# Shared experts by groups of four batches, routing in two halves, and one power per batch in a fused two-layer transformer kernel

## The edit

- The shared experts work on four batches at once. A unit (one expert, one half of its 256 hidden features) has the weights stationary and 512 tokens moving, so its result is already turned and the transposes fall away. There are 16 units; four of them stand in the drain of the second attention.
- The routing is done in two halves. The steps for the first eight batches are spread over the batches of the second attention, and its 32 scatters wait only for that half.
- Each expert has a fixed region of 16 tiles in the grid, which now has 272 tiles. All of it is filled, from one SBUF row with the spare numbers in it; the 79 tiles are loaded from tile numbers that VectorE computes (`f_src`).
- In the first attention one addition and one power on GpSimd cover four values of three different batches, with one small product behind them, and the final normalisation moves from VectorE to ScalarE, at a lag of 8 batches instead of 6.
- The exponential of the router's logits is taken once for each half.

```diff
+NTILE = E * TMAX + E
...
+GB = 4
+UNITS = B // GB * SH * KC
+RING = 6
...
-                          f_fill.unsqueeze(1).to_broadcast([P, NSLOT, D])).then_inc(l_fill, 16)
-            sp.dma_start(grid[:, D:XW], a["spare"]).then_inc(l_fill, 16)
+            sp.dma_start(f_fill[:, D + E:XW], a["spare"]).then_inc(l_fill, 16)
...
+            sp.wait_ge(l_fill, 16 * 3)
+            sp.dma_start(grid.rearrange("(a p) w -> p a w", p=P),
+                          f_fill.unsqueeze(1).to_broadcast([P, NTILE, XW])).then_inc(l_fill, 16)
...
+                tile = sp.value_load(f_src[0:1, t.b:t.b + 1], min_val=0, max_val=NTILE - 1)
+                sp.dma_start(s_x[t.ring(SR)], grid_tiles[:, bass.ds(tile, 1), :].rearrange("p a w -> p (a w)"))\
+                    .then_inc(l_sx[t.ring(SR)], 16)
+
+            for b in range(HB):
+                store_shared(b)
+            sp.wait_ge(f_routed, 4)
+            for e in range(4, 7):
+                sp.dma_start(W[:, e, :], a["f_w"][e]).then_inc(l_w[1], 16)
+            for b in range(HB, B - 2):
+                store_shared(b)
+            sp.wait_ge(f_routed, 5)
+            for i in range(3):
+                sp.wait_ge(l_sc[i], 64 * ((B + 2 - i) // 3))
+            wait(sp, h_up, turn(3 * GB - 1), 1)
+            for i in range(SR):
+                load_slot(Slot(i, i, 0))
...
+            def a_power_(t):
+                if not t.peeled or t.b < B:
+                    wait(pool, a_sq, t, 2)
+                    wait(pool, a_relu, t, 2, back=2)
+                else:
+                    wait_end(pool, a_relu)
+                if not t.peeled or t.b < B + 4:
+                    wait(pool, a_osq, t, 1, back=4)
+                    wait(pool, a_y, t, 1, back=6)
+                else:
+                    wait_end(pool, a_y)
+                wait(pool, stats, t, 2, back=6)
+                wait(pool, normed, t, 1, back=8)
+                if t.peeled and t.b == 0:
+                    pool.wait_ge(a_ready, 1)
+                pool.tensor_tensor(a_var[t.p][:, 1:5], a_var[t.p][:, 1:5], eps, ALU.add).then_inc(a_pow.sem, 1)
+                wait(pool, a_pow, t, 1)
+                pool.tensor_tensor(a_pw[t.p][:, 1:5], a_var[t.p][:, 1:5], c("half"), ALU.pow).then_inc(a_pow.sem, 1)
+                wait(pool, a_pow, t, 2)
+                hold(pool)
+                pool.tensor_scalar(a_pw[t.p][:, 0:1], a_var[t.p][:, 0:1], a_pw[t.p][:, 1:2], -1.0,
+                                   ALU.mult, ALU.mult).then_inc(a_pow.sem, 1)
...
-            pool.wait_ge(f_routed, 2)
             for b in range(B):
+                if b % HB == 0:
+                    pool.wait_ge(f_routed, 2 + 2 * (b // HB))
...
+            def h_up_(t):
+                e, part, group = t.b % GB // KC, t.b % KC, t.b // GB
+                if t.b == 0:
+                    pe.wait_ge(l_w[0], 16 * 11)
+                    wait(pe, d_max.again(1), turn(B - 1), 2 * NQ)
+                wait(pe, f_xt, turn(GB * group + GB - 1), 1)
+                wait(pe, h_mul, t, 1, back=2)
+                for half in range(2):
+                    at = half * EF + part * P
+                    m = product(bank[3 + 2 * t.p + half][:].rearrange("p (a t) -> p a t", a=GB),
+                                [W[:, E + e, 2 * k * EF + at:2 * k * EF + at + P] for k in range(KC)],
+                                [f_xT[:, GB * group:GB * (group + 1), k, :] for k in range(KC)])
+                m.then_inc(h_up.sem, 1)
+
+            def h_down_(t):
+                group = t.b // GB
+                wait(pe, h_mul, turn(GB * group + GB - 1), 1)
+                if t.b == 0:
+                    wait(pe, d_y.again(1), turn(B - 1), 1)
+                if t.b == 1:
+                    pe.wait_ge(f_routed, 2)
+                wait(pe, h_yc, t, 1, back=2)
+                mine = slice(t.b % GB * P, (t.b % GB + 1) * P)
+                product(bank[(2, 7)[t.p]][:, 0:D], [g_a[(GB * group + k) % RING][:, mine] for k in range(SH * KC)],
+                        [W[:, E + k // KC, (4 + k % KC) * EF:(5 + k % KC) * EF] for k in range(SH * KC)])\
+                    .then_inc(h_dp.sem, 1)
+
+            def f_pos_(half):
+                flat = lambda v: v.rearrange("p b e -> p (b e)")
+                first, mine = HB * half, slice(HB * half, HB * (half + 1))
+                lower = flat(f_sum[0])[:, E * max(first - 1, 0):E * (first + HB - 1)]
+                o = f_places[half]
+                pe.wait_ge(l_fc, 32)
+                pe.wait_ge(f_routed, 1 + 2 * half)
+                if half == 0:
+                    wait(pe, d_pTc.again(1), turn(B - 1), NQ)
+                pe.matmul(o[:, 0:HB * E], fc("tri"), flat(f_sel[:, mine]), start=True, stop=False)
+                m = pe.matmul(o[:, E * (half == 0):HB * E], fc("ones"), lower, start=False, stop=True)
+                if half == 1:
+                    m = pe.matmul(o[:, HB * E:(HB + 1) * E], fc("ones"), f_sum[0][:, B - 1, :], start=True, stop=True)
+                m.then_inc(f_pos, 1)
...
+                last = lambda stage: None if n == 0 else stage
+                rounds.append([(d_pT_(0), 5), (d_proj_, 3), (d_back_, 6), (last(h_fill_(1)), 6), (d_pT_(1), 5),
+                               (d_scores_, 4), (d_atp_, 6), (c_scatter_ if n == 0 else None, 0),
+                               (last(h_fill_(2, 3)), 7), (last(f_turn_), 7), (d_pT_(2), 5), (d_v_, 3),
+                               (last(f_lg_), 7), (d_pT_(3), 5), (d_out_, 6), (last(f_first_pos_), 6), (d_turn_, 2),
+                               (d_pv_, 5), (last(h_fill_(0)), 5)])
...
-            def h_up_(t):
-                for e in range(SH):
-                    wait(pe, h_mul, t, e + 1, back=1)
-                    product(bank[2 + e][:], [f_xT[:, t.b, k, :] for k in range(KC)],
-                            [W[:, E + e, 2 * k * EF:2 * (k + 1) * EF] for k in range(KC)]).then_inc(h_up.sem, 1)
-
-            def h_turn_(t):
-                wait(pe, h_mul, t, 2)
-                wait(pe, h_ac, t, 1, back=2)
-                transposes(bank[4 + t.p], lambda k: f_a[0][:, k * P:(k + 1) * P], SH * KC, P).then_inc(h_ap.sem, 1)
-
-            def h_down_(t):
-                wait(pe, h_ac, t, 1)
-                wait(pe, h_yc, t, 1, back=2)
-                product(bank[6 + t.p][:, 0:D], [f_aT[t.p][:, k, :] for k in range(SH * KC)],
-                        [W[:, E + k // KC, (4 + k % KC) * EF:(5 + k % KC) * EF] for k in range(SH * KC)])\
-                    .then_inc(h_dp.sem, 1)
-
-            pe.wait_ge(l_w[0], 16 * 11)
-            for i in range(B + 2):
-                if i < B:
-                    h_up_(turn(i))
-                if 0 <= i - 1 < B:
-                    h_turn_(turn(i - 1))
-                if 0 <= i - 2 < B:
-                    h_down_(turn(i - 2))
-                if i == ROUTED_AFTER:
...
+            for u in range(GB, UNITS):
+                h_up_(turn(u))
+                if u % GB < 2:
+                    for b in (2 * (u % GB), 2 * (u % GB) + 1):
+                        h_down_(turn(GB * (u // GB - 1) + b))
+                if u == HB - 1:
+                    f_pos_(1)
+            for b in range(B - GB, B):
+                h_down_(turn(b))
...
+            def a_final_(t):
+                wait(act, a_pow, t, 3, back=-6)
+                act.activation(X[:, t.b, 0:D], y[t.p][:], ACT.Identity, scale=a_pw[t.p][:, 1:2],
+                               bias=a_pw[t.p][:, 0:1]).then_inc(normed.sem, 1)
+
+            pipelined(act, [(a_final_, 8), (a_osq_, 5), (a_fTc_, 3), (a_sq_, 1), (a_relu_, 2), (a_atc_, 4)])
...
+            def h_silu_(t):
+                wait(act, h_up, t, 1)
+                wait(act, h_mul, t, 1, back=2)
+                act.activation(g_h[t.p], bank[3 + 2 * t.p][:], ACT.Silu).then_inc(h_silu.sem, 1)
...
+            first_half = {8: lambda: f_groups_(0), 9: lambda: f_best_(0), 10: lambda: f_pick_(0, 0),
+                          11: lambda: f_pick_(0, 1), 12: lambda: f_pick_(0, 2), 13: lambda: f_pick_(0, 3),
+                          14: lambda: f_sums_(0), 15: lambda: f_weights_(0)}
+
+            def h_mul_(t):
+                wait(dve, h_silu, t, 1)
+                if t.b >= RING:
+                    wait(dve, h_dp, turn((t.b - RING) // GB * GB + GB - 1), 1)
+                dve.tensor_tensor(g_a[t.b % RING], g_h[t.p], bank[4 + 2 * t.p][:], ALU.mult).then_inc(h_mul.sem, 1)
...
+            f_place_(0)
             f_groups_(1)
...
+            ready(2)
+            f_best_(1)
+            ready(3)
+            f_pick_(1, 0)
+            ready(4, 0, 1)
+            f_pick_(1, 1)
+            ready(5, 2, 3)
+            f_pick_(1, 2)
+            ready(6)
+            f_pick_(1, 3)
+            ready(7)
+            f_sums_(1)
+            f_weights_(1)
+            ready(8, 4, 5)
+            f_place_(1)
```

(178 more changed lines are left out.)

181 lines of the change are left out of this document (48 added, 133 removed).

## The program it belongs to

```python
def _L1_ffn_ref(hidden_states, router_w, bias, gate_w, up_w, down_w, sh_gate_w, sh_up_w, sh_down_w):
    x = hidden_states.reshape(-1, D)
    topk_idx, tw = _route(x, router_w, bias)      # 4 of 16 experts for each token
    combine = (jax.nn.one_hot(topk_idx, E, dtype=tw.dtype) * tw[..., None]).sum(1)
    h = jnp.einsum('td,edf->etf', x, gate_w)
    u = jnp.einsum('td,edf->etf', x, up_w)
    y = jnp.einsum('etf,efd->etd', jax.nn.silu(h) * u, down_w)
    routed = jnp.einsum('etd,te->td', y, combine)
    sh = jax.nn.silu(x @ sh_gate_w) * (x @ sh_up_w) @ sh_down_w
    return (routed + sh).reshape(hidden_states.shape)
```

## The kernel as it stood

| What | Value |
|---|---|
| Time, median of 3 runs | 1013.03 us (1012.64 to 1014.21) |
| The profiled execution: its own time, its span | 1015.96 us, 1014.1 us |
| TensorE matmul busy | 883.9 us (87%) |
| VectorE busy | 579.2 us (57%) |
| ScalarE busy | 438.1 us (43%) |
| GpSimd busy | 432.5 us (43%) |
| Mean granted TensorE clock | 0.938 of full speed |

### Profiler output for the unedited kernel

The page is one execution under the profiler, slowest core; times in us unless marked ns, Lnnn a source line. Parts: engine busy times, 40 slices in busy tenths (PEclk is TensorE's granted clock), DMA queues, the critical chain, the costliest instruction groups (busy, mean ns, idle before and its releaser), DMA issues.

```text
span 1014.1 us, 19554 instructions
## 1 busy us (share of the span) xinstructions
PE 883.9 (87%) x5726; PEld 633.2 (62%) x5727; DVE 579.2 (57%) x1675; ACT 438.1 (43%) x1167; POOL 432.5 (43%) x603
## 2 busy tenths in 40 slices
PE   5888799677779999999999955899699999999970
PEld 2555599555658888888888743456455555555540
DVE  2889758664248999878777767722123333333325
ACT  1444355334137777767676731122122223322223
POOL 3799512103054555332322200377534455544453
PEclk9999899796879999999999977899899999999995
DMA  6620011997010000003232103163425555554547
GB/s 222 203 69 21 11 37 43 292 134 103 20 46 1 3 2 2 7 13 110 74 111 74 38 1 124 55 231 132 158 46 88 88 87 86 86 86 85 89 62 253
DMA packets 71788, 85.99 MB, mean 85 GB/s; under 512 B 18208, under 2 KB 63136, under 8 KB 71200
## 3 DMA queue, kind: packets, MB, share of 16 engines
q1 hardware_dynamic: 56544, 63.05, 24.3%
q0 software_dynamic: 14448, 19.34, 10.6%
q10 hardware_dynamic: 720, 2.63, 0.7%
HBM read 48.76 MB, written 36.97 MB: 85 GB/s over the span
## 4 chain that ended last, share of the span: by engine, by line
PE 68%; POOL 10%; DVE 10%; issue 5%; DMA 4%; ACT 2%; POOLq 0%; SPq 0%; DVEq 0%; ACTq 0%
PE bank L913 42%; PE bank L926 7%; POOL grid L868 6%; PE bank L1273 6%; PE bank L1259 3%; PE bank L1283 3%; DMA inT<-in_xT 2%; PE bank L1254 1%; POOL arena L787 1%; DMA const<-in_const 1%; DVE arena L2049 1%; DMA ys<-arena 1%; PE bank L1068 1%; POOL arena L782 1%; PE bank L905 1%
## 5 line engine op out<-in xcount | busy, mean ns | idle before, releaser
L913 PE MATMUL bank<-arena 128*128 (+7 forms) x1312 | 418.1, 459 | 17.7 <-ACT arena L1443 9.4
L913 PEld LDWEIGHTS bank<-arena 128*128 128x128 f32 (+1 forms) x1312 | 232.7, 197 | 122.7 <-issue 86.6
L878 POOL DMA_INDIRECT ys<-arena x79 | 122.6, 1552 | 137.3 <-DVE arena L2173 126.2
L926 PEld LDWEIGHTS bank<-const,arena 128*128 128x128 f32 x636 | 77.8, 142 | 89.4 <-issue 73.9
L926 PE MATMUL bank<-const,arena 128*128 128x128 f32 x636 | 104.3, 279 | 20.1 <-DVE arena L2062 10.3
L2165 DVE SCALAR_TENSOR_TENSOR arena<-arena,bank 128x256 f32<-128x256 f32 x79 | 38.0, 480 | 146.7 <-ACT arena L1637 146.7
L765 POOL TENSOR_TENSOR lr<-mv,const 128x1 f32<-128x1 f32 x64 | 12.1, 188 | 243.1 <-DVE mv L1681 243.1
L2049 DVE TENSOR_REDUCE arena<-bank 128x4 f32<-128x512 f32 x128 | 86.7, 677 | 38.4 <-PE bank L1259 38.4
L1637 ACT ACTIVATE arena<-bank 128x256 f32<-128x256 f32 x79 | 30.3, 383 | 174.6 <-PE bank L913 174.6
L913 PE MATMUL bank<-arena,inT 128*128 128x256 f32 (+1 forms) x256 | 86.1, 464 | 18.9 <-DMA inT<-in_xT 10.2
L1587 ACT ACTIVATE arena<-arena 128x512 f32<-128x512 f32 x128 | 81.1, 633 | 34.8 <-DVE arena L2052 34.4
(11 more groups left out here) (266 smaller groups left out, 1337.8 us busy)
## 6 DMA issues: line engine op xcount, KB each, us to landing
arena<-in_f_w SPq DMA_DIRECT2D x18, 768.0 KB, 4.7
arena<-grid SPq DMA_DIRECT2D x79, 137.0 KB, 2.2
grid<-arena SPq DMA_DIRECT2D x1, 10112.0 KB, 43.9
inT<-in_ctxT SPq DMA_DIRECT2D x32, 128.0 KB, 2.1
arena<-ys SPq DMA_DIRECT2D x8, 512.0 KB, 6.8
inT<-in_xT SPq DMA_DIRECT2D x16, 128.0 KB, 2.1
X<-in_x SPq DMA_DIRECT2D x1, 2048.0 KB, 8.4
arena<-in_c_w SPq DMA_DIRECT2D x2, 1024.0 KB, 6.5
```

The costliest lines, as they stand in the source:

```text
L878: pool.indirect_dma_start(ys, bass.IndirectOffsetOnAxis(ap=number, axis=0), s_y[t.ring(YR)], None, compute_op=ALU.add).then_inc(l_sy[t.rin ...
L913: m = pe.matmul(o, lhs[k], rhs[k], start=k == 0, stop=k == n - 1)
L926: m = pe.transpose(o[:, k * width:(k + 1) * width], src(k), ident[0:width, 0:width])
```

## On the chip

The edit saved 1.1% of the run time.

The changed kernel took 1002.44 us (median of 4 runs, 999.21 to 1003.46) against 1013.61 us: ratio 0.9885, 95% interval 0.986 to 0.991, so 11 us (1.1%) faster. The time lies in the predicted range; 25 us of gain were forecast.

What follows compares the result with a forecast made beforehand. Scatter on GpSimd and shared experts on TensorE, ending together, were taken to bound the routed experts' start. Gains 24 + 4 - 3 = 25 us gave 988 us, range 975 to 1003.

Steps and rivals of the forecast that it cites:

- The scatter's start: GpSimd's scatter between second attention and routed experts: starts at 622 us, needing only the first eight batches' routing, instead of about 646.
- The scatter's length: GpSimd before the routed experts: the 64 scatters take 81 us and end at 703, first routed tile at about 708.
- 24 us forecast for the first routed product: Start of the routed experts: first routed tile at about 708 us instead of 732.1, 24 us gained.
- TensorE must follow: Shared experts on TensorE: about 5.15 us a batch without transposes, starting near 633, ending near 702, together with the scatter.
- Four units in the drain take off 14 us: Second attention's drain: four shared-expert units of 3.4 us there take 14 us off TensorE's 82 us for 16 batches.
- The first attention gains 4 us: First attention, limited by GpSimd: one power saves over 1 us of a 5.9 us batch; 4 us gained with longer drain.
- Routing pieces cost the second attention 3 us: Second attention: routing pieces of 2 to 3 us use up VectorE's slack, about 3 us lost.
- The fill of the grid as the way to the other side: Fill ahead of second attention's weights: 43.9 us become about 162; at half rate about 1090 us total; chance of slower 0.06.

## Looking back

### Why the prediction was right in direction and wrong in size

**The cause of the gain, and of its size.** The change is 11 us faster because the scatter of the first eight batches no longer waits for the routing of the other eight. Counted from the first softmax attention, the scatter starts 25.4 us earlier. With one wait for both halves put back, the kernel took 1042.3 us in its one run. TensorE had to follow: its shared products ended 14.6 us earlier, counted in the same way. Had they ended as before, the first routed product could have come at most 7.1 us earlier (an estimate: it started 7.1 us behind their end); no run split the scatter without the new form of the shared experts. The forecast was 25 us, and the missing part is mainly a new wait: the second half's scatters stand 7.86 us, since their places are computed behind unit 8 of the shared experts in VectorE's program. With the places moved ahead of that unit the kernel took 992.1 us (ratio 0.9737, against 0.9885 for the change as it was). Most of the rest are 4 us forecast for the first attention, which did not come.

**The scatter's start: right.** The forecast set it at 622 us. It was 617.9 in the profile, which is 3.9 us ahead from an earlier stage, and 621.7 in the run with the places moved, which is not.

**The scatter's length: the step that failed.** The forecast let the 64 scatters run through in 81 us and end at 703. It had the second half of the routing complete near 633, long before the first 32 scatters, at 41 us, were through near 663. In the changed kernel those were through at 658.6, but the places of the second half were known only at 666.2, and the last scatter was issued at 707.05. VectorE, which has units of the shared experts between the steps of that routing, finished the weights at 653.9; then it stood 6.69 us for unit 8's silu, with 2.4 us of work on the places queued behind it. The Trainium skill (PSUM — Partial Sum Buffer, "Engine vs sequencer instructions") says that the queues of ScalarE, VectorE and GpSimd are strict FIFO. The trace agrees: the places needed nothing that unit 8 makes, and they were computed only after it (663.74 behind 660.63 us). Of the 24 us forecast for the first routed product, 15.2 were there (425.9 us behind the first softmax attention instead of 441.1). With the places moved it came 417.8 us behind it, so 23.3 of the 24 were.

**TensorE must follow: the start was close, the length mis-sized.** The forecast gave the shared products 69 us, from 633 to 702. They ran from 625.6 to 706.4, 81 us. Of the extra 12, two idle stretches of 2.94 and 1.41 us took 4.4, the products that count the places 1.3, and two units at half clock (granted 0.55 and 0.59) took 6.6 and 6.3 us instead of the 3.45 us that one takes at full clock, together 6.0. This was still not the limit: TensorE then waited 6.47 us for the tile. Behind it the first routed tiles ran at 0.51 of the clock, where the kernel before, after 7.14 us of idling, had 0.74. Of the 15.2 us, 13.0 were left when the last routed product began (964.65 instead of 981.62 us, which is 17.0, less the 3.9 gained earlier). The clock of those tiles is the likely reason; why it differed stays open.

**Four units in the drain take off 14 us: wrong for TensorE's end.** With all 16 units behind the drain TensorE ended at 707.2 us, as in the run with the places moved, and the kernel took 1002.8 us, like the changed kernel (1002.4). The units shorten the stretch behind the drain, but it starts that much later: in the drain they hold up the attention's last batch by 5.0 us, and behind it TensorE idles 5.2 us for VectorE.

**The first attention gains 4 us: wrong, although its loop gained them.** From one query and key sum to the next it is 5.3 us instead of 5.9. TensorE no longer waits for ScalarE's copies there (3.7 us from 60 to 97 us in the kernel before) but for the input loads:

```profile
PE bank L956 <- DMA inT<-in_xT: 1.4, 5, 0.4
```

VectorE's last statistics came 5.1 us earlier (120.34 against 125.39 us). All of it was lost before the second sublayer's products, which start 1.0 us later than before. The changed kernel's timeline from 113 to 131 us shows where:

```profile
114.49 4.58 PE L956 MATMUL bank<-arena 128*128 128x256 f32 x20 [0.46 <-ACT arena L1516]
...
120.72 1.01 POOL L836 TENSOR_TENSOR arena<-arena,const 128x4 f32<-128x4 f32 x1
...
122.44 1.02 POOL L836 TENSOR_TENSOR arena<-arena,const 128x4 f32<-128x4 f32 x1
...
123.96 0.60 ACT L1526 ACTIVATE X<-y,arena 128x256 f32<-128x256 f32 x1 [1.12 <-POOL arena L839]
124.47 0.57 ACT L1533 ACTIVATE arena<-bank 128x512 f32<-128x512 f32 x1
...
125.41 0.38 ACT L1488 COPY xT<-bank 128x256 f32<-128x256 f32 x1
125.94 0.66 PE L969 MATMUL bank<-const,X 128*128 128x128 f32 x2 [6.64 <-ACT xT L1488]
```

TensorE had the folded weights of the second sublayer done at 119.1. ScalarE, which now makes the final normalisation (L1526), copies them (L1533) and the first turned batch (L1488) only after its last normalisation, so TensorE stood 6.64 us. That last normalisation is itself late: behind VectorE's last sum GpSimd makes two more powers of four values, 1.0 us each, before it. So the loss has two parts, the longer drain on GpSimd and the order of ScalarE's program. This is read from the trace; no run moved those copies, and how the loss divides is open. This part alone, put into the kernel before, gave a ratio of 0.9973 (0.9938 to 1.0009), and TensorE stood 6.65 us at the same place.

**Routing pieces cost the second attention 3 us: right in the loop, but little of it reached the scatter.** VectorE's statistics of the batch that ends the loop, in the kernel before:

```profile
588.54 0.43 DVE L1672 BATCH_NORM_STATS2 bn<-y 128x6 f32<-128x256 f32 x1
```

and in the run with the places moved, which goes into that attention at the same time:

```profile
592.28 0.43 DVE L1757 BATCH_NORM_STATS2 bn<-y 128x6 f32<-128x256 f32 x1
```

These are 3.7 us. Up to about 540 us both run alike (539.83 and 539.99); then a batch takes 10.5 to 10.9 us instead of 10.0. The drain gives most of it back: from there to the last batch's statistics it was 26.1 us before, 23.4 in that run, and 18.4 with no units in the drain. So 1.0 us was left at the last batch (615.68 against 614.65 us), and it lies within the scatter's measured start; the forecast's sum took the 3 us off beside it.

**The fill of the grid as the way to the other side: did not happen.** The fill landed in 135.1 us, under the 162 estimated, and the second attention lost nothing by it: in the run with the places moved VectorE reaches at 470.34 us the aggregate that it reached at 470.50 in the kernel before.

**The 4 us that one profile has more.** From 250 to 275 us the kernel before, the changed kernel, the run with the places moved, and the run with the first attention's part alone show (stretch, length, busy PE, PEld, DVE, ACT, POOL, then the granted clock, DMA share, GB/s):

```profile
250.00:275.00 25.00, 21.26 (x78) 16.84 (x78) 2.51 (x7) 5.96 (x13) 1.74 (x4) 0.80 0.00 0
250.00:275.00 25.00, 18.52 (x87) 14.69 (x87) 5.03 (x15) 6.57 (x14) 1.88 (x4) 1.00 1.12 313
250.00:275.00 25.00, 19.66 (x112) 15.98 (x112) 2.93 (x7) 7.13 (x15) 1.88 (x4) 0.86 1.12 314
250.00:275.00 25.00, 18.64 (x122) 15.31 (x123) 3.61 (x9) 8.82 (x19) 1.88 (x4) 1.00 0.02 6
```

The granted clock was 0.80, 1.00, 0.86 and 1.00. The code of the second and third is the same up to there, and the third starts its first softmax attention at 290.84 us, like before. What made the difference between executions stays open.

### What to carry to other kernels

When work is split in halves so that a slow queue can start early, look at the second half's release as well: find the instruction that raises its semaphore and ask what stands before it in that engine's program. Work put into a drain is free only if it neither delays the last batch nor leaves the engine idle behind it. When an operation moves to an engine with idle time, look at what that engine has to do first in the next stage, for it now comes after the moved work.

### What the runs showed of the hardware

- A power on GpSimd took 0.55 to 0.58 us for one value per partition, 0.70 for two, 1.05 for four. Joining 1 + 1 + 2 of them saves 0.8 us, not two thirds.
- In the changed kernel idle stretches of 2.9 to 6.5 us on TensorE were each followed by products at a granted clock of 0.51 to 0.59. The length of the stretch alone did not tell what follows: 7.14 us were followed by 0.74 in the kernel before, and 2.51 us (up to 626.4) by 1.00.
- The same instructions in the third sublayer ran at a granted clock of 1.00 in the changed kernel's profile and 0.86 in that of the run with the places moved; the next sublayer started 3.8 us apart.
- The fill of 37,264 KB from one repeated SBUF row landed in 135.1 us, or 282 GB/s with 1,024 bytes to a KB; before, 10,112 KB took 43.9 us, or 236 GB/s.
